# A gated cross-attention block with an 8-bit feed-forward: TensorE's order in a group dealt anew, the end quantised through 8-bit integers, the last product read from PSUM

## The edit

ORDER gets 17 entries in place of 19, and none of them is a visit without scores before it. The copy of the maxima, a cast, becomes a scalar_tensor_tensor of the same values. After the last group, VectorE transposes and scales the bank SCR where it lies in PSUM, and ScalarE's last copy to U is gone. In the end stage, x and h are scaled and written as 8-bit integers (`xi`, `hi`), whose conversion rounds and saturates, and then widened to bfloat16 by a copy; the adding of MAGIC and the clips are gone. ScalarE rounds less of h, GpSimd more, and VectorE makes three of the four copies of the turned x in place of two. The gate and up products use the bank pairs in another order, and the down product runs through its six tiles of rows forwards and backwards in turn.

```diff
 AHEAD = 8
 TILE0 = GH * KT
 ORDER = [
-    ([], 1),
-    ([(2, 2), (1, 0)], 3),
-    ([(0, 2), (3, 2)], 4),
-    ([(1, 1), (1, 1)], 1),
-    ([(1, 1), (1, 1)], 3),
-    ([(0, 2), (3, 2)], 5),
+    ([(2, 2), (1, 0)], 4),
+    ([(1, 2), (2, 1)], 3),
+    ([(0, 1), (2, 2), (1, 0)], 3),
+    ([(1, 2), (2, 0)], 3),
     ([(0, 2), (3, 2)], 3),
-    ([(2, 2), (1, 0)], 2),
-    ([(1, 2), (2, 2), (1, 0)], 1),
-    ([(0, 2), (2, 0)], 3),
-    ([(2, 2), (1, 1)], 3),
-    ([(0, 1), (2, 1), (1, 1)], 3),
+    ([(0, 2), (3, 0)], 3),
+    ([(0, 2), (2, 1), (1, 1)], 3),
+    ([(1, 2), (2, 2), (1, 2), (2, 0)], 3),
+    ([(1, 2), (2, 1)], 4),
+    ([(1, 1), (1, 1), (1, 1)], 3),
     ([(2, 2), (1, 0)], 3),
     ([(0, 2), (3, 2)], 3),
-    ([(1, 2), (2, 0)], 3),
-    ([(1, 1), (1, 2), (1, 0)], 3),
-    ([(1, 2), (2, 1)], 3),
-    ([(2, 2), (1, 0)], 3),
-    ([(1, 2), (2, 2)], 2),
+    ([(1, 1), (1, 1), (1, 0)], 2),
+    ([(0, 2), (2, 0)], 3),
+    ([(0, 2), (2, 1), (1, 1)], 3),
+    ([(1, 1), (1, 1), (1, 0)], 3),
+    ([(0, 2), (2, 2)], 3),
 ]
 MXR, EXR, SCR = 2, 2, 3
...
         hid = KSf[:, 0:IT * NQ].rearrange("p (i n) -> p i n", i=IT)
         xq = probs[:].rearrange("p a b n -> p (a b n)").bitcast(BF16)[:, 0:TOK * D].rearrange("p (t d) -> p t d", t=TOK)
         xqT = probs[:].rearrange("p a b n -> p (a b n)").bitcast(BF16)[:, TOK * D:2 * TOK * D].rearrange("p (a n) -> p a n", a=HALVES)
+        hi = probs[:].rearrange("p a b n -> p (a b n)")[:, 4096:4096 + IT * NQ // 4].bitcast(I8).rearrange("p (i n) -> p i n", i=IT)
+        xi = probs[:].rearrange("p a b n -> p (a b n)")[:, 4096 + IT * NQ // 4:4096 + IT * NQ // 4 + TOK * D // 4].bitcast(I8).rearrange(
+            "p (t d) -> p t d", t=TOK)
         qs = QSf[:, :]
         wT = qs[:, 0:2 * HALVES * FF].rearrange("p (w a n) -> p w a n", w=2, a=HALVES)
         wdT = qs[:, 2 * HALVES * FF:2 * HALVES * FF + IT * D].rearrange("p (i d) -> p i d", i=IT)
...
                 return slots[SLOT[slot_at[e]]][:, :, 0:width(e)]
             return k_parts[:, :, KCH[e[2]][0]:KCH[e[2]][0] + width(e)]
-        LENT, LOWERED = 3, 4
+        LENT = 3
         OWN = 2
         POOLED = [k for k in range(NB * IT - 2) if k % 3 != 2]
         pooled = lambda k: sum(i <= k for i in POOLED)
         direct = lambda k: k + 1 - pooled(k)
+        def gu_pair(k):
+            return k % 2 if k < 4 else (k - 2) % 4
+        def gu_bank(k):
+            return 2 * gu_pair(k)
+        def gu_before(k):
+            return max([q for q in range(k) if gu_pair(q) == gu_pair(k)], default=None)
         def tile_read(eng, k):
...
                 if r < P:
                     pool.wait_ge(h_pool, pooled(k))
             pool.wait_ge(sch_ready, 1)
-            for n in range(1, NB):
-                h = hid[:, LENT:IT - 1, QB * n:QB * n + QB]
-                pool.tensor_scalar(h, h, col(INVH), MAGIC, ALU.mult, ALU.add).then_inc(hp_ready, 1)
+            for n in range(NB):
+                i0 = LENT + 1 if n == 0 else LENT
+                pool.tensor_scalar(hi[:, i0:IT - 1, QB * n:QB * n + QB], hid[:, i0:IT - 1, QB * n:QB * n + QB], col(INVH), 0.0,
+                                   ALU.mult, ALU.add).then_inc(hp_ready, 1)
             for t in range(TOK - 4):
                 pool.wait_ge(y_tmp, t + 1)
                 pool.tensor_tensor(xn[:, t, :], xn[:, t, :], x_sb[:, t, :], ALU.add).then_inc(y_ready, 1)
...
                 if n >= 0 and i % TILE0 == AHEAD:
                     output_out(n // NG, n % NG)
                 exp_tile(i)
-            output_out(NB - 1, NG - 1)
             act.wait_ge(var2, TOK)
...
             for n in (1, 3):
                 if n == 3:
                     act.wait_ge(xn2_ready, 2)
-                act.activation(xn2(n), xn2(n), ACT.Identity, scale=col(INVX), bias=magic[:, 0:1]).then_inc(f_u, 1)
-            for n in range(2):
-                turned_x(n)
+                act.activation(xi[:, 4 * n:4 * n + 4, :], xn2(n), ACT.Identity, scale=col(INVX)).then_inc(f_u, 1)
+            turned_x(0)
             act.wait_ge(scales_ready, 1)
             for k in range(NB * IT):
...
                 act.wait_ge(gu_mm, k + 1)
                 if k >= 4:
                     tile_formed(act, k - 4)
-                act.activation(silu[0:r, k % 4, :], PS[0:r, 2 * (k % 4), :], ACT.Silu, scale=winv[0:r, 0, i:i + 1]).then_inc(silu_ready, 1)
+                act.activation(silu[0:r, k % 4, :], PS[0:r, gu_bank(k), :], ACT.Silu, scale=winv[0:r, 0, i:i + 1]).then_inc(silu_ready, 1)
                 if k in POOLED:
-                    act.activation(upb[0:r, k % 4, :], PS[0:r, 2 * (k % 4) + 1, :], ACT.Identity, scale=winv[0:r, 1, i:i + 1]).then_inc(up_ready, 1)
+                    act.activation(upb[0:r, k % 4, :], PS[0:r, gu_bank(k) + 1, :], ACT.Identity, scale=winv[0:r, 1, i:i + 1]).then_inc(up_ready, 1)
             act.wait_ge(sch_ready, 1)
             def round_h(n, r, i0, i1):
-                h = hid[0:r, i0:i1, QB * n:QB * n + QB]
-                act.activation(h, h, ACT.Identity, scale=scal[0:r, INVH:INVH + 1], bias=magic[0:r, 0:1]).then_inc(hu_ready, 1)
-            def lower_clip_h(n, r, i0, i1):
-                act.activation(hq[0:r, i0:i1, QB * n:QB * n + QB], hid[0:r, i0:i1, QB * n:QB * n + QB], ACT.Relu,
-                               bias=unmagic[0:r, 0:1]).then_inc(hl_ready, 1)
+                act.activation(hi[0:r, i0:i1, QB * n:QB * n + QB], hid[0:r, i0:i1, QB * n:QB * n + QB], ACT.Identity,
+                               scale=scal[0:r, INVH:INVH + 1]).then_inc(hu_ready, 1)
             for n in range(NB):
-                i0, i1 = (OWN, IT - 1) if n == 0 else (0, LENT)
-                round_h(n, P, i0, i1)
+                round_h(n, P, *((OWN, LENT + 1) if n == 0 else (0, LENT)))
                 round_h(n, ILAST, IT - 1, IT)
-                if n:
-                    act.wait_ge(hu_ready, 2 * n + 2)
-                    lower_clip_h(n, P, 0, LENT)
-                    act.wait_ge(hp_ready, n)
-                    lower_clip_h(n, P, LENT, LOWERED)
-                    lower_clip_h(n, ILAST, IT - 1, IT)
         @block.tensor
...
             for k in range(NB * IT):
                 n, i = k // IT, k % IT
                 r = irows(i)
-                if k == 1:
-                    turn_x(1)
-                    turn_x(2)
-                if k == 2:
-                    turn_x(3)
-                if k in (0, 2):
-                    pe.wait_ge(turned_act, 1 if k == 0 else 2)
-                if k == 2:
-                    pe.wait_ge(turned_dve, 2)
-                if k >= 4:
-                    tile_read(pe, k - 4)
+                if 1 <= k <= 3:
+                    turn_x(k)
+                if k == 0:
+                    pe.wait_ge(turned_act, 1)
+                if k == 4:
+                    pe.wait_ge(turned_dve, 3)
+                if gu_before(k) is not None:
+                    tile_read(pe, gu_before(k))
                 for w in range(2):
                     for a in range(HALVES):
-                        mm = pe.matmul(PS[0:r, 2 * (k % 4) + w, :], wT[:, w, a, P * i:P * i + r], xqT[:, a, QB * n:QB * n + QB], start=(a == 0), stop=(a == 1))
+                        mm = pe.matmul(PS[0:r, gu_bank(k) + w, :], wT[:, w, a, P * i:P * i + r], xqT[:, a, QB * n:QB * n + QB], start=(a == 0), stop=(a == 1))
                 mm.then_inc(gu_mm, 1)
             tile_read(pe, NB * IT - 4)
-            keep_warm(WARM_H, 0)
+            keep_warm(WARM_H, gu_bank(NB * IT - 4))
             pe.wait_ge(spread_ready, 1)
             pe.matmul(PS[:, 1, 0:P], ones, diag[:, 0, :], start=True, stop=True).then_inc(spread_mm, 1)
             keep_warm(WARM_D, 0)
             for t in range(TOK):
-                pe.wait_ge(hq_ready, 4 * (t // 4) + 2)
+                pe.wait_ge(hq_ready, 4 + 2 * (t // 4))
                 if t >= 6:
                     pe.wait_ge(y_tmp, t - 5)
-                for i in range(IT):
+                for k in range(IT):
+                    i = k if t % 2 == 0 else IT - 1 - k
                     r = irows(i)
-                    mm = pe.matmul(PS[:, t % 6, 0:D], hq[0:r, i, P * t:P * t + P], wdT[0:r, i, :], start=(i == 0), stop=(i == IT - 1))
+                    mm = pe.matmul(PS[:, t % 6, 0:D], hq[0:r, i, P * t:P * t + P], wdT[0:r, i, :], start=(k == 0), stop=(k == IT - 1))
                 mm.then_inc(d_mm, 1)
...
                 dve.wait_ge(nm_ch, 3 * n + 2)
                 dve.wait_ge(m_out, 64 * n)
-                dve.tensor_copy(nparts[:, 0, :].bitcast(F32R), nmT[:, :]).then_inc(nm_ch, 1)
+                dve.scalar_tensor_tensor(nparts[:, 0, :].bitcast(F32R), nmT[:, :], 1.0, nmT[:, :], ALU.mult, ALU.max).then_inc(nm_ch, 1)
                 dve.wait_ge(nm_ch, 3 * n + 3)
                 dve.tensor_tensor(nparts[:, 1, :], nmT[:, :], nparts[:, 0, :], ALU.subtract).then_inc(nparts_ready, 1)
...
             for b in range(NB):
                 body(b, b == NB - 1)
             n = NB * NG - 1
-            dve.wait_ge(u_ready, n + 2)
```

(77 more changed lines are left out.)

## The program it belongs to

```python
# attention: 16 heads of 16, SCALE = 1/4
q = layernorm(x) @ Wq.T + bq;  k = ctx @ Wk.T + bk;  v = ctx @ Wv.T + bv
attn = softmax(einsum('bihd,bjhd->bhij', q, k) * SCALE)
x = x + tanh(g_xattn) * (einsum('bhij,bjhd->bihd', attn, v).reshape(...) @ Wo.T + bo)

# feed-forward, 256 -> 704 -> 256, everything fake-quantised to 8 bits
def act_fake_quant(x, clip):
    scale = sigmoid(clip) * max(abs(x)) / 127           # one scale for the whole tensor
    return clip_(round(x / scale), -128, 127) * scale
def weight_fake_quant(w):                               # one scale for each row
    scale = max(abs(w), axis=1) / 127
    return clip_(round(w / scale), -128, 127) * scale
xq = act_fake_quant(layernorm(x), clip_x)
gate = xq @ weight_fake_quant(w_gate).T;  up = xq @ weight_fake_quant(w_up).T
h = act_fake_quant(silu(gate) * up, clip_down)
x = x + tanh(g_ffn) * (h @ weight_fake_quant(w_down).T)
```

## Where the time went without the edit

| what | before |
|---|---|
| time, median of three runs | 680.97 us (680.14 to 683.22) |
| the profiled execution | 679.81 us, span 678.0 us |
| granted TensorE clock, mean | 0.998 |
| busy: TensorE / weight loads / VectorE / ScalarE / GpSimd | 642.7 / 313.5 / 596.7 / 527.0 / 114.3 us |
| evictions of U (L732), 16 of them | starts from 111.1 to 604.6 us |
| VectorE's reductions of maxima (L1201), 384 | 450.3 us busy, 40.5 us idle before them |
| ScalarE's exponentials (L741), 832 | 436.9 us busy, 85.1 us idle before them |
| the first SiLU begins; the last rounding scale is ready; the span ends | 623.85; 652.31; 678.0 us |

### Profiler output for the unedited kernel

How to read it: one execution, slowest core, us unless ns; L and a number is a source line. 1 busy time by engine, 2 the same in 40 slices (tenths; PEclk the granted TensorE clock), 3 DMA queues, 4 the chain that set the end, 5 groups by cost and what they waited for, 6 DMA issues and landing times.

```text
span 678.0 us, 13956 instructions
## 1 busy us (share of the span) xinstructions
PE 642.7 (95%) x5601; PEld 313.5 (46%) x5604; DVE 596.7 (88%) x755; ACT 527.0 (78%) x982; POOL 114.3 (17%) x117
## 2 busy tenths in 40 slices
PE   8888999999999999999999999999999999998986
PEld 6534443534353434343444444444444444457473
DVE  6797799989899999999999999999999985678886
ACT  3256788888887879787988898988888887765965
POOL 4615703100000000000000000000000003201845
PEclk9999999999999999999999999999999999999999
DMA  8666600200100010000000010101000001000003
GB/s 213 180 208 198 221 2 27 54 27 12 34 13 26 13 32 13 26 19 27 22 16 19 27 30 9 43 5 33 10 11 9 6 11 53 10 1 1 0 1 125
DMA packets 26995, 30.33 MB, mean 45 GB/s; under 512 B 12001, under 2 KB 18658, under 8 KB 26930
## 3 DMA queue, kind: packets, MB, share of 16 engines
q1 hardware_dynamic: 25330, 26.55, 13.7%
q0 software_dynamic: 560, 2.16, 1.0%
q10 hardware_dynamic: 1040, 0.72, 0.4%
HBM read 17.32 MB, written 7.93 MB: 37 GB/s over the span
## 4 chain that ended last, share of the span: by engine, by line
PE 75%; ACT 12%; DVE 9%; issue 2%; DMA 1%; ACTq 0%; DVEq 0%
PE PS L930 30%; PE PS L919 21%; PE PS L897 15%; ACT probs L741 6%; DVE mx L1201 4%; PE PS L995 2%; PE PS L857 2%; PE PS L868 2%; ACT KSf L799 1%; ACT V L793 1%; ACT big L803 1%; ACT U L732 1%; DMA probs<-in_WkT 1%; ACT V L795 1%; PE PS L824 1%
## 5 line engine op out<-in xcount | busy, mean ns | idle before, releaser
L741 ACT ACTIVATE probs<-PS 128x512 f32<-128x512 f32 (+1 forms) x832 | 436.9, 601 | 85.1 <-PE PS L919 73.9
L1201 DVE TENSOR_REDUCE mx<-PS 128x2 f32<-128x1024 f32 x384 | 450.3, 1218 | 40.5 <-PE PS L897 37.7
L930 PE MATMUL PS<-probs,V 128*32 128x128 f32 (+4 forms) x3048 | 240.6, 408 | 13.7 <-ACT U L732 13.2
L897 PE MATMUL PS<-KS,QS 64*128 64x512 f32 (+1 forms) x1024 | 238.3, 402 | 8.1 <-DVE mx L1201 7.3
L919 PE MATMUL PS<-QS,KS 64*128 64x512 f32 (+1 forms) x832 | 244.3, 437 | 0.8 <-ACT probs L725 0.8
L919 PEld LDWEIGHTS PS<-QS,KS 64*128 64x128 f32 (+1 forms) x832 | 111.0, 180 | 110.5 <-ACT probs L741 95.1
L897 PEld LDWEIGHTS PS<-KS,QS 64*128 64x128 f32 x1024 | 114.4, 185 | 72.1 <-DVE mx L1201 43.6
L930 PEld LDWEIGHTS PS<-probs,V 128*32 128x32 f32 (+1 forms) x3048 | 67.0, 108 | 120.2 <-issue 60.1
L631 POOL TENSOR_TENSOR big<-U,R 128x512 f32<-128x512 f32 x15 | 19.3, 1285 | 427.0 <-DMA R<-r_scr 427.0
L868 PE MATMUL PS<-ident 128*128 128x128 f32 x214 | 27.2, 291 | 1.8 <-POOL ident L554 1.8
L868 PEld LDWEIGHTS PS<-ident 128*128 128x128 f32 x214 | 26.8, 207 | 2.6 <-POOL ident L554 1.8
(11 more groups left out here) (156 smaller groups left out, 365.1 us busy)
## 6 DMA issues: line engine op xcount, KB each, us to landing
QS<-q_scr SPq DMA_DIRECT2D x42, 128.0 KB
q_scr<-probs SPq DMA_DIRECT2D x7, 512.0 KB, 3.2
KS<-k_scr SPq DMA_DIRECT2D x6, 400.2 KB, 4.6
out<-xn SPq DMA_DIRECT2D x16, 128.0 KB, 1.7
R<-r_scr SPq DMA_DIRECT2D x60, 32.0 KB, 1.8
x_sb<-in_x SPq DMA_DIRECT2D x3, 512.0 KB, 6.5
KS<-probs SPq DMA_DIRECT2D x12, 100.1 KB, 2.9
KS<-probs SPq DMA_DIRECT2D x12, 100.0 KB, 2.4
```

The costliest lines, as they stand in the source:

```text
L741: act.activation(probs[0:r, (i // GH) % PRING, j, :], PS[0:r, score_bank(i), :], ACT.Exp, scale=SCALE).then_inc(exp_done, 1)
L897: mm = pe.matmul(PS[:, bank, k * w:k * w + w], QR[r0:r0 + HALF, g, p, P * t:P * t + P], KR[r0:r0 + HALF, PAIRS * g + p, n0:n0 + w], start= ...
L930: mm = pe.matmul(PS[32 * j:32 * j + 32, SCR, P * q0:P * q1], V[0:r, kt, GH * g + j, :], probs[0:r, (KT * n + kt) % PRING, j, P * q0:P * q1 ...
L1201: dve.tensor_reduce(top[:, p, :, t], PS[:, bank:bank + 2, :], AX.X, ALU.max).then_inc(mx_reduced, 1)
```

## On the chip

Faster: a run takes 3.3% less time than it did.

The changed kernel takes 659.17 us (median of four, 658.57 to 661.13) against 682.1 us (680.14 to 683.72) for the kernel before, whose three runs now have a fourth beside them, a ratio of 0.967, 95% interval 0.9634 to 0.9707.

The account below looks back on a forecast made before the run. The prediction took TensorE to bound the attention groups, with VectorE close behind. Its terms, 17 (groups) + 2 (x) + 4.5 (h) + 0.2, summed to a gain of 23.7 us; it forecast 658 us, range 651 to 667.

Parts of the forecast that it names:

- The wait at the border is filled with due work: Group borders: TensorE's 0.87 us idle before its first product is filled with scores and maxima; about 0.85 each, 12 us.
- Two visits fewer save a fixed 0.5 to 0.6 us a group: Attention groups: each visit dropped from TensorE's list saves its fixed part, estimated at 0.14 plus 0.2 us.
- TensorE binds the groups, VectorE is near, so 0.2 us is given back: Attention groups: VectorE's 30.7 us comes within a microsecond of the shortened period, costing 0.2 us a group.
- 1.2 us net, 17 us in 14 intervals: Attention groups: border wait and fewer visits, less the 0.2 given back, net 1.2 x 14 = 17 us.
- The rival: the long steps starve ScalarE or pile up maxima: Attention groups: long steps cost 1.5 us a group; with widening at one element a cycle about 684 us; slower: 0.03.
- The 8-bit path for x gives 2 us: End stage: x's second clip goes and two ScalarE turns move to VectorE, so SiLU starts some 2 us earlier.
- the rival of one element a cycle: End stage: the widening runs at one element a cycle; with the long steps' cost about 684 us; slower: 0.03.
- The 8-bit path for h gives 4.5 us, with TensorE setting the pace: End stage: rounding and clips of h shrink, TensorE paces at 3.5 us a block and starts 3 us earlier: 4.5 us.
- The last product from PSUM gives at most 0.5: After the last group: gives at most 0.5 us, as the projection beside it ends no sooner.

## Looking back

### Why the prediction was right, and where its terms were off

The forecast of 658 us, 651 to 667, held the measured 659.17. The main cause is the group's border. Before, TensorE's first product of each group stood idle 0.87 us for ScalarE's copy of the last result bank; now three scores and two halves of a maxima chunk (scores made for VectorE's row maxima) stand in front of it. With this one change in the old list of TensorE's order, and the new end stage in both, the kernel took 665.9 us in place of 680.7.

In what follows a visit is a place in the list where TensorE turns from scores to a product with V. A steady group is one of the twelve between the first and the last interval between evictions, and a plain group is a steady one in which no small VectorE operation is held up by GpSimd.

- *The wait at the border is filled with due work, 0.85 us a group, 12 us in all.* Right. TensorE's wait for the copy was 0.88 us a steady group before and is gone. With only the border of the old list merged, plain groups fell from 32.63 to 31.59 us, 1.04 each: this wait and one visit. With a visit put back at the border of the new list they rose from 31.48 to 32.41, and the kernel took 672.2 us in place of 659.2.
- *Two visits fewer save a fixed 0.5 to 0.6 us a group.* This term was about twice too large. The visit at the border gave 0.16 us beyond the wait, and the other removed visit together with all the re-dealing 0.11, so 0.27 in all. Nor is the price fixed: one visit put into the longest step cost 0.9 us in every steady group, where it held back a chunk of maxima and left VectorE idle for 1.13 us, and half a microsecond more in the seven groups in which a small VectorE operation now began inside GpSimd's multiply. That these waits are the whole cost is read from the trace and not shown by a run.
- *TensorE binds the groups, VectorE is near, so 0.2 us is given back.* What binds the new group is not settled. In the changed kernel the chain that ended last runs through TensorE alone from 145 to 541 us, which fits the step. But with the longest step split TensorE has no idle time either in groups that take 0.9 us more, so its full busy time proves little: the ends of matmuls in a profile are modelled. VectorE was not within a microsecond of the period: from 145 to 541 us it sat idle 28.4 us in 12 groups before, 2.4 a group, and 19.4 in 12.6 groups after, 1.5 a group. No wait of TensorE for VectorE shows in the steady groups of the changed kernel, so the 0.2 us given back was not needed; it made up for most of the excess on the visits.
- *1.2 us net, 17 us in 14 intervals.* The plain groups gained 1.17, and the 14 intervals 16.7 us together, but this is luck in part. Four of the twelve steady groups of before were 0.87 us longer (3.5 us in all), because VectorE's subtraction of the maxima was caught behind GpSimd's multiply of 1.3 us; in the new list it ends before the multiply starts. Keeping the two apart in the list with the merged border brought all its steady groups to 31.6 us. Against that, the first interval gained nothing. It took 34.6 us in the changed kernel's profile in place of 33.1, with the granted clock at 0.83 of full speed from 110 to 120 us, so in part at 1.2 GHz; in a run of the same list with the granted clock at 1.00 there it took 33.2.
- *The rival: the long steps starve ScalarE or pile up maxima, 1.5 us a group.* It did not come. ScalarE's idle time fell from 5.1 to 3.7 us a steady group and VectorE's from 2.4 to 1.5, and splitting the longest step made the kernel slower, 677.6 us.
- *The 8-bit path for x gives 2 us.* It gave 1.4 to the first SiLU, and 0.3 of that went in the tiles behind it. The step counted two copies of the turned x that move from ScalarE to VectorE, and the change moves one. The widening takes 0.69 us for 1024 elements, as the pass from float32 to bfloat16 on SBUF did; the rival of one element a cycle did not come. The Trainium skill ("VectorE: DVE Perf Modes", What auto-detection actually checks) says that a single source and a destination that are both in SBUF, with their outermost dimensions both even or equal, are worked in a mode of two elements a cycle. The trace agrees with that: the 8-bit source took the same 0.69 us as the float32 one.
- *The 8-bit path for h gives 4.5 us, with TensorE setting the pace.* This term was mis-sized by a factor of three. The down product started 2.1 us sooner after the scale (4.3 us against 6.4), where 3 were forecast, and ended 3.7 us sooner (17.8 against 21.6), but the end came only 1.6 us sooner. The step that failed is that TensorE's product, once quicker, would end the kernel. GpSimd's twelve residual adds now follow one another from 643.5 to 655.2, its last one came 1.6 us sooner than before, and the last four stores stand behind it in SyncE's order, one about every 0.5 us. With these adds cut to a quarter of their columns the stretch fell from 24.1 to 21.4 us, and the kernel took 656.05 us. With the old list and the new end the kernel took 680.7 us against 683.4, so everything but the order is worth 2.7 us where 6.7 were forecast.
- *The last product from PSUM gives at most 0.5.* It gave nothing: the projection beside it ran to 608.2 before and to 592.1 after, both 3.7 us behind the last product's end (604.5 and 588.5). VectorE's transpose of the bank did not begin sooner either, 0.7 us behind that end in both, as VectorE was normalising until then.

The total was near because the end's shortfall of about 4 us was met by the long groups that vanished (3.5 us), which the prediction did not foresee. The terms add up to 23.7 us, which from 680.97 leaves 657.3 and not 658; the medians lie 22.9 apart and the two profiles 18.7.

### What to carry to other kernels

Where a program's border makes one engine wait for another's copy, look for due work that needs nothing from that copy, and put it in front; here it gave about 1 us in each of the 12 steady groups. Read a near-balanced loop by the idle time of every engine, the one with a short queue above all, and don't price an inserted step by its own length: look at what it delays, and at which operations of other engines it shifts onto each other. When a pass becomes quicker at the end of a program, ask which engine is next to finish, which engine the new pass holds up, and what stands in a queue behind the last piece.

### What the runs showed of the hardware that was not expected

- A small VectorE operation with two SBUF sources (128 x 32) took 0.19 us alone and 1.16 to 1.26 us in the kernel before when it began inside GpSimd's multiply of 1.3 us; it ended within 0.06 us of it. Where it began 0.01 us ahead of the multiply it took 0.19. With the longest step split the copy, which in the new kernel also has two SBUF sources, took 1.00 to 1.13 us in place of 0.18 in the same way. Ordered apart, the subtraction was never above 0.194 us.
- GpSimd can be held up too. In the end stage of the changed kernel GpSimd's add of 128 x 256 took 0.72 us beside VectorE's products of one PSUM and one SBUF source, 0.90 beside VectorE's adds of two SBUF sources, and 1.95 or 1.81 when it met a widening cast of 1.74 us. The timeline of after:

```profile
644.20 1.95 POOL L667 TENSOR_TENSOR xn<-xn,x_sb 128x256 f32<-128x256 f32 x1
...
644.35 1.74 DVE L1448 CAST big<-probs 128x2560 bf16<-128x2560 int8 x1
...
646.97 0.72 POOL L667 TENSOR_TENSOR xn<-xn,x_sb 128x256 f32<-128x256 f32 x1
```

The Trainium skill ("GPSIMD Engine Reference", 8. Key points) has the two engines share their SBUF interfaces, with contention when VectorE works in a two-port mode or has two SBUF inputs. The trace agrees, and gives its size here: up to 1.1 us for the subtraction and up to 1.2 us for the add, and 1.6 us for a quarter-width add (1.90 in place of 0.32) beside the same 1.74 us cast.
